# Relaying the slot tables that interleave attention, token and expert work on one core

**Trace summary.** One profiled execution on the slowest core, in us unless ns is written; L12 is line 12 of the kernel. 1 busy time (PEld: TensorE's weight loads), 2 busy tenths in 40 slices (PEclk: granted clock), 3 DMA queues, 4 the chain that ended last, 5 costly groups with the idle time before them and its releaser, 6 DMA issues.

```text
span 702.4 us, 26736 instructions
## 1 busy us (share of the span) xinstructions
PE 656.7 (93%) x11632; PEld 365.4 (52%) x11632; DVE 539.3 (77%) x1068; ACT 477.0 (68%) x1193; POOL 277.7 (40%) x354
## 2 busy tenths in 40 slices
PE   7789999999999999999999999999999999999974
PEld 6436555445645455444555455454554545554652
DVE  5587878788797887878788787878879788787556
ACT  2488785976668755886658775697567866688522
POOL 1143215314662076511953047521665118311173
PEclk9699999999999999999999999999999999999999
DMA  4000000000000000000000000000000000000001
GB/s 165 1 2 3 1 3 2 4 1 3 18 2 2 2 3 18 2 2 2 4 18 2 2 2 18 3 2 2 3 18 1 3 1 4 18 2 3 2 3 32
DMA packets 9428, 6.66 MB, mean 9 GB/s; under 512 B 8672, under 2 KB 8672, under 8 KB 9184
## 3 DMA queue, kind: packets, MB, share of 16 engines
q1 hardware_dynamic: 9312, 4.97, 2.5%
HBM read 2.87 MB, written 2.10 MB: 7 GB/s over the span
## 4 chain that ended last, share of the span: by engine, by line
PE 53%; DVE 21%; ACT 9%; POOL 8%; issue 7%; DMA 0%; SPq 0%; DVEq 0%; ACTq 0%; POOLq 0%
PE s_bank L524 21%; PE s_bank L492 15%; DVE nmax L916 9%; ACT p L792 7%; PE s_bank L612 5%; PE s_bank L687 3%; DVE e2t L1127 3%; POOL y L358 3%; PE s_bank L676 2%; POOL ys L366 2%; PE s_bank L504 2%; DVE st L933 1%; DVE hatt L1112 1%; PE s_bank L534 1%; ACT e1t L843 1%
## 5 line engine op out<-in xcount | busy, mean ns | idle before, releaser
L792 ACT ACTIVATE p<-s_bank,nmax 128x512 f32<-128x512 f32 x512 | 348.2, 691 | 147.4 <-DVE nmax L916 146.3
L916 DVE TENSOR_REDUCE nmax<-s_bank 128x1 f32<-128x512 f32 x512 | 325.6, 681 | 54.1 <-PE s_bank L492 53.7
L492 PE MATMUL s_bank<-kf,g 64*64 64x512 f32 x2048 | 262.6, 599 | 7.1 <-ACT p L792 3.3
L524 PE MATMUL s_bank<-p,woz 64*64 64x256 f32 x4096 | 246.1, 377 | 6.4 <-ACT p L792 3.1
L524 PEld LDWEIGHTS s_bank<-p,woz 64*64 64x64 f32 x4096 | 159.3, 133 | 125.1 <-issue 40.5
L349 POOL TENSOR_TENSOR woz<-cst,rz 128x256 f32<-128x256 f32 x126 | 74.7, 614 | 263.9 <-DVE rz L922 263.9
L492 PEld LDWEIGHTS s_bank<-kf,g 64*64 64x64 f32 x2048 | 72.3, 134 | 100.1 <-issue 48.5
L792 ACT ACTIVATION_READ_ACCUMULATOR p<-s_bank,nmax 128x1 f32 x512 | 105.3, 206 | 0.0
L928 DVE STREAM_TRANSPOSE m<-s_bank 128x512 f32<-128x512 f32 x64 | 45.6, 712 | 22.3 <-PE s_bank L524 22.3
L1220 POOL TENSOR_TENSOR st<-st,power 128x8 f32<-128x8 f32 x24 | 39.6, 1649 | 48.6 <-DVE st L943 48.6
L358 POOL TENSOR_TENSOR y<-y,gt 128x768 f32<-128x768 f32 x28 | 41.3, 1476 | 35.7 <-DVE gt L1096 20.5
(11 more groups left out here) (118 smaller groups left out, 507.0 us busy)
## 6 DMA issues: line engine op xcount, KB each, us to landing
tower_out<-o SPq DMA_DIRECT2D x16, 128.0 KB, 2.8
cst<-consts SPq DMA_DIRECT2D x1, 1070.0 KB, 8.3
e2t<-ids SPq DMA_DIRECT2D x1, 768.0 KB, 5.5
cst<-consts SPq DMA_DIRECT2D x1, 416.0 KB, 6.1
cst<-consts SPq DMA_DIRECT2D x1, 288.0 KB, 3.8
e2t<-ids SPq DMA_DIRECT2D x1, 256.0 KB, 3.3
cst<-consts SPq DMA_DIRECT2D x1, 3.0 KB, 1.6
```

The costliest lines, as they stand in the source:

```text
L492: last = pe.matmul(double[half(q), 512 * r:512 * r + 512], g[half(r), a // 2 % 2, a % 2, first:first + 64], kf[half(r), par, a // 4, :], s ...
L524: last = pe.matmul(bank("PV", i, a)[half(q), 512 * hh:512 * hh + 256], woz[half(r), kept, 2 * mm + hh, :], keys[:, q, :, :], start=(part = ...
L792: nc.scalar.activation(p[:, 8 * kept + c % 8, :], bank("S", i, c - r)[:, 512 * r:512 * r + 512], ACT.Exp, bias=nmax[:, c % 16:c % 16 + 1], ...
L916: nc.vector.tensor_reduce(nmax[:, c % 16:c % 16 + 1], bank("S", i, c - r)[:, 512 * r:512 * r + 512], AX.X, ALU.max, negate=True).then_inc( ...
```

**Starting point.**

- time, median of 3 runs: 701.65 us (701.38 to 705.04)
- span of the profiled execution: 702.4 us
- TensorE (PE) busy: 656.7 us, 93%
- VectorE (DVE) busy: 539.3 us, 77%
- ScalarE (ACT) busy: 477.0 us, 68%
- GpSimd (POOL) busy: 277.7 us, 40%
- granted TensorE clock, mean: 0.988

**Computes.**

```python
h1 = relu(x @ W1 + b1); h2 = h1 @ W2 + b2
h = layernorm(h2) * gamma + beta + 0.1 * (x @ Wres + bres)
# attention: 8 query heads, one key and one value head of 64 rows, 512 positions
xn = layernorm(h)
attn = softmax(q @ k * scale); h = h + concat(attn @ v) @ Wo
# experts: 6, the best 2 of each token are weighted
x2 = layernorm(h)
out = h + sum over the top 2 of 6 experts of weight * mlp3(x2)
```

**Patch.** All five tables get new numbers. GpSimd's tasks, which stood at the numbers of VectorE's, get numbers of their own (OS, LNA_POOL, LN2_POOL, Y_POOL and so on); the two halves of the second token product, one task before, get one slot each (the third number of TOK). The first pair's preparation, which ran through a loop over the slots, is written as plain steps in the same order; its value product moves from slot 20 to slot 38 of the first body. The last turn's two pieces of the value product change places in the tail (FIN1 and FIN2), and three waits are added where the order alone no longer guards the value tile.

```diff
 WARM0, WARM, WARM_T = 14, 10, 12
 
 
-V_FIRST, V_FIRST_ACT = 20, 21
-
-A = {'Q': 10, 'RZ': 7, 'PV': (12, 15), 'MT': 15, 'G': 10}
-
-
-P = {'H1': 5,
- 'H1_ACT': 5,
- 'TOK': (8, 11),
- 'TOK_DVE': 11,
- 'LNA': 11,
- 'SQA': 11,
- 'LNA2': 12,
- 'LNB': 21,
- 'SQB': 23,
- 'LNB2': 27,
- 'T': 31,
- 'T_ACT': (31, 31),
- 'V': 35,
- 'V_ACT': (34, 35)}
-
-
-F = {'FIN': 12,
- 'LN': 13,
- 'SQ': 15,
- 'LN2': 16,
- 'T': 23,
- 'T_ACT': 21,
- 'R': 30,
- 'R_ACT': 30,
- 'L': 33,
- 'GATE': (33, 36, 38, 43, 45, 52, 58),
- 'GATE_ACT': (33, 47),
- 'E1': (36, 45, 51),
- 'E1_ACT': (37, 44, 49),
- 'E2': (40, 46, 55),
- 'E2_DVE': (42, 46, 55),
- 'Y': (57, 60, 63, 63),
- 'Y_DVE': (57, 61, 63, 63)}
-
-
-
-Z = {'FIN': 11,
- 'LN': 11,
- 'SQ': 15,
- 'LN2': 17,
- 'T': 23,
- 'T_ACT': 22,
- 'R': 24,
- 'R_ACT': 23,
- 'L': 24,
- 'GATE': (25, 27, 27, 28, 36, 45, 69),
- 'GATE_ACT': (25, 41),
- 'E1': (40, 47, 49),
- 'E1_ACT': (41, 47, 52),
- 'E2': (55, 56, 63),
- 'Y': (65, 73, 78, 82),
- 'Y_DVE': (70, 71, 74, 76),
- 'E2_ACT': (55, 61, 64)}
-
-
-L = {'FIN0': 63,
- 'FIN1': 11,
- 'FIN2': 9,
- 'LN': 7,
- 'SQ': 0,
- 'LN2': 8,
- 'T': 20,
- 'T_ACT': 0,
- 'R': 31,
- 'R_ACT': 2,
- 'L': 38,
- 'GATE': (17, 20, 21, 24, 28, 34, 52),
- 'GATE_ACT': (11, 57),
- 'E1': (21, 38, 40),
- 'E1_ACT': (11, 19, 19),
- 'E2': (38, 47, 51),
- 'E2_ACT': (18, 37, 58),
- 'YB': (19, 57, 63, 63),
- 'Y': (57, 60, 63, 63),
- 'Y_DVE': (61, 63, 63, 63)}
-
-
-
+V_FIRST, V_FIRST_ACT = 38, 37
+
+
+A = {
+    "Q": 9, "RZ": 7, "PV": (13, 15), "MT": 15, "G": 8, "OS": 6}
+
+
+P = {
+    "H1": 5, "H1_ACT": 5, "TOK": (8, 8, 9), "TOK_DVE": 9, "LNA": 11, "SQA": 11, "LNA2": 13, "LNB": 25,
+    "SQB": 26, "LNB2": 29, "T": 36, "T_ACT": (35, 35), "V": 38, "V_ACT": (37, 37), "LNA_POOL": 11,
+    "LNA2_POOL": 20, "LNB_POOL": 25, "LNB2_POOL": 29}
+
+
+F = {
+    "FIN": 12, "LN": 13, "SQ": 15, "LN2": 16, "T": 23, "T_ACT": 23, "R": 28, "R_ACT": 25, "L": 33,
+    "GATE": (32, 37, 38, 41, 44, 51, 52), "GATE_ACT": (32, 44), "E1": (39, 47, 50), "E1_ACT": (39, 47, 49),
+    "E2": (43, 51, 53), "E2_DVE": (43, 51, 53), "Y": (56, 57, 61, 63), "Y_DVE": (56, 57, 61, 63),
+    "LN_POOL": 11, "LN2_POOL": 18, "Y_POOL": (55, 59, 62, 63)}
+
+
+Z = {
+    "FIN": 9, "LN": 9, "SQ": 23, "LN2": 24, "T": 30, "T_ACT": 28, "R": 32, "R_ACT": 31, "L": 40,
+    "GATE": (40, 54, 59, 62, 63, 64, 67), "GATE_ACT": (45, 70), "E1": (34, 44, 48), "E1_ACT": (39, 42, 52),
+    "E2": (63, 63, 65), "Y": (69, 77, 97, 98), "Y_DVE": (70, 76, 88, 94), "E2_ACT": (66, 67, 69),
+    "LN_POOL": 21, "LN2_POOL": 26, "Y_POOL": (78, 97, 105, 105)}
+
+
+L = {
+    "FIN0": 63, "FIN1": 17, "FIN2": 19, "LN": 16, "SQ": 19, "LN2": 26, "T": 33, "T_ACT": 29, "R": 35,
+    "R_ACT": 30, "L": 40, "GATE": (31, 32, 35, 35, 35, 46, 46), "GATE_ACT": (42, 56), "E1": (35, 37, 40),
+    "E1_ACT": (33, 35, 46), "E2": (45, 45, 46), "E2_ACT": (52, 52, 58), "YB": (46, 49, 56, 56),
+    "Y": (46, 49, 56, 56), "Y_DVE": (48, 59, 61, 63), "LN_POOL": 7, "LN2_POOL": 38,
+    "Y_POOL": (49, 63, 55, 63)}
...
@@ second token product, TensorE
-                if slot == P["TOK"][1]:
-                    pe.wait_ge(h1_sb, kk + 1)
+                if step >= 2:
+                    part = step - 2
+                    if part:
+                        pe.wait_ge(tok_half, kk + 1)
+                    else:
+                        pe.wait_ge(h1_sb, kk + 1)
...
+                    last.then_inc(tok_ps if part else tok_half, 1)
...
@@ TensorE, the next pair's preparation
+                for step in range(4):
+                    if kk > 1 and slot == (P["H1"], *P["TOK"])[step]:
+                        tokens(kk, step)
...
@@ TensorE, fin_part(0) and FIN
+                    pe.wait_ge(v_sb, 2 * i + 2)
...
@@ ScalarE
             def values_out(kk, par, b2):
+                wait(act, fin_ps, kk - 1)
                 act.wait_ge(v_ps, kk + 1)
...
@@ TensorE, the head
+            for step in range(4):
+                tokens(0, step)
+            tokens(1, 0)
...
+            for step in range(1, 4):
+                tokens(1, step)
+            pe.wait_ge(ln_dve[1], 1)
+            warm(WARM, ring[RING - 1])
+            turned(0)
...
@@ GpSimd
-                if slot == P["LNA"]:
+                if slot == P["LNA_POOL"]:
                     centre(0, kk, tok[:, :, 0:C])
-                if slot == P["LNA2"]:
+                if slot == P["LNA2_POOL"]:
                     deviation(0, kk)
...
-                    if slot == f["Y_DVE"][j] and not (last and j % 2):
+                    if slot == f["Y_POOL"][j] and not (last and j % 2):
...
-                    found = at(slot, A["RZ"], i)
-                    if found and (slot >= A["RZ"] or prev) and found != LAST:
+                    found = at(slot, A["OS"], i)
+                    if found and (slot >= A["OS"] or prev) and found != LAST:
                         over_sums(pool, nc.gpsimd, *found)
```

More of the change, by code:

```diff
@@ L149, in prep @@
         for name, first in (("H1", P["H1"]), ("TOK", P["TOK"][0]), ("T", P["T"]), ("V", P["V"])):
-            if slot == first and not (name == "V" and kk == 0) and not (name in ("H1", "TOK") and kk == 1):
+            if slot == first and not (name in ("H1", "TOK") and kk == 1):
                 order.append((name, kk))
@@ L166, in ffn @@
                 order.append(("Y", i, j))
[L168 to L172, removed]
+    order.extend([("H1", 0), ("TOK", 0), ("H1", 1), ("QK",), ("TOK", 1), ("T", 0), ("Q", 0, 0)])
     for i in range(PAIRS):
@@ L185, in ring_order @@
                 order.append(("PV", *found))
+            if i == 0 and slot == V_FIRST:
+                order.append(("V", 0))
             if i + 1 < PAIRS:
                 prep(i + 1, slot)
-            if i == 0 and slot == V_FIRST:
-                order.append(("V", 0))
             if i:
@@ L210, in read_at @@
         return SLOTS * i + 16 * (e - 1) + A["G"] + 1
-    if name == "QK" or name in ("H1", "TOK") and i == 1:
-        return P["T"] - SLOTS
+    if name == "QK" or name in ("H1", "TOK") and i < 2:
+        return i - SLOTS
     if name == "V" and i == 0:
@@ L547, in values, with tokens @@
                 last.then_inc(v_ps, 1)
-            def tokens(kk, slot):
+            def tokens(kk, step):
                 features = feat[:, kk, :]
-                if slot == P["H1"]:
+                if step == 0:
                     pe.wait_ge(feats, 1 if kk < 2 else 2)
@@ L563, in tokens @@
                     last.then_inc(h1_ps, 1)
-                if slot == P["TOK"][0]:
+                if step == 1:
                     free("TOK", kk)
@@ L574, in tokens @@
                                           skip_group_check=True)
-                if slot == P["TOK"][1]:
-                    pe.wait_ge(h1_sb, kk + 1)
-                    double = bank("TOK", kk)
[L578 to L592, removed]
+                if step >= 2:
[4 more added lines that the diff above has]
+                        pe.wait_ge(h1_sb, kk + 1)
+                    double = bank("TOK", kk)
+                    for n in range(4):
+                        for r in range(2):
+                            t = 4 * ((r + part) % 2) + n
+                            for q in range(2):
+                                first = t * 128 + 64 * q
+                                last = pe.matmul(double[half(q), t * 128:t * 128 + C], h1t[half(r), first:first + 64],
+                                                 k("w2")[half(r), :], start=False, stop=(part == 1),
+                                                 skip_group_check=True)
+                    last.then_inc(tok_ps if part else tok_half, 1)
@@ L594, in prep, with turned @@
+            def turned(kk):
+                pe.wait_ge(ln_step[1], LN_STEP[1] * kk + 3)
+                free("T", kk)
+                last = turn_halves(bank("T", kk), lambda t, rows, c: xn[rows, t, :], 8)
+                last.then_inc(t_ps, 1)
             def prep(kk, par, slot):
-                if kk != 1:
-                    tokens(kk, slot)
+                for step in range(4):
+                    if kk > 1 and slot == (P["H1"], *P["TOK"])[step]:
+                        tokens(kk, step)
@@ L597, in prep @@
                 if slot == P["T"]:
[L598 to L602, removed]
+                    turned(kk)
+                if slot == P["V"]:
                     values(kk, par)
@@ L620, in fin_part @@
                 i, par = PAIRS - 1, (PAIRS - 1) % 2
+                if n == 0:
+                    pe.wait_ge(v_sb, 2 * i + 2)
                 pe.wait_ge(mtd, HH * i + HH - 2 + n)
@@ L734, in body @@
                     products(i, slot, True, prev)
+                    if not prev and slot == V_FIRST:
+                        values(0, 0)
                     if nxt:
                         prep(i + 1, 1 - par, slot)
-                    if not prev and slot == V_FIRST:
-                        values(0, 0)
                     if prev:
@@ L752, in _ @@
             pe.wait_ge(load_tok, 16)
[L753 to L767, removed]
```

(63 more changed lines are left out.)

**Effect.** New time over old: 0.9535, so faster.

The kernel takes 669.45 us (median of four runs, 668.29 to 672.91) against 701.51 us before (701.09 to 705.04): a ratio of 0.9535, 95% interval 0.9512 to 0.9558, so 4.6% faster. The span of the profiled execution fell from 702.4 to 671.1 us.

A forecast was written before the change was run, and what follows sets the result against it. TensorE was taken to bound the kernel between head and tail, with only its idle time able to shrink: 701.65 - 6.5 (steady waits) - 1.5 (tail) = 693.6 us, predicted as 694 us, range 685 to 704 us.

The forecast's parts named there:

- TensorE's busy time of about 657 us is a floor: Whole kernel: the change takes away no arithmetic, so only TensorE's idle time can shrink, some 20 us over 540 us.
- 3.05 in 80 us: Steady middle: TensorE's idle time, 80.00 - 76.95 us, taken as all that could shrink, some 20 us over 540 us.
- About half of the 13.4 us of waits back: Steady pairs: four recurring TensorE waits, at query products, scores (two) and second expert product, shrink by 6 to 7 us.
- The reason given for the expert products: Steady pairs: more slots between first and second expert products shorten the second's 2.8 us wait for the first one's eviction.
- Queries read out two slots earlier: Steady pairs: reading queries out at slot 8, before 10, eases query products' 5.0 us wait behind exponentials over six pairs.
- GpSimd's own slots save nothing by themselves: GpSimd's divided weights go ahead of the long norm tasks; no saving by itself, as GpSimd hardly holds TensorE up.
- together about 1.5 us: Tail: part of pair 6's outputs moves there and 0.75 us of the value product is hidden, about 1.5 us together.
- The swapped pieces of the value product: Tail: one piece now runs before the last turn is awaited, which hides its 0.75 us.
- The head keeps its time: Start of the kernel: the head keeps its order and its time, no change.
- The other side: New waits replace old; pair 6's expert work lengthens the tail by 5 us: about 706 us; slower by over 0.5%: 0.17.

**Why the prediction was wrong.**

It forecast 694 us (685 to 704) and the kernel took 669.45: the direction and the kind of saving were right, and the size was four times too small, 8 us forecast against 32 measured.

- **The main cause.** A body is here the time from the first score product of one pair to that of the next, and six of the eight are alike. TensorE sets the time of the steady bodies, and it stalled because the next product's PSUM bank or input wasn't free. The new tables A, P and F, together, take these stalls away: such a body went from 82.55 to 77.14 us against 75.9 us of products at their undisturbed pitch, and the six bodies together are 31.8 us shorter, the whole span 31.3. With the new A, P and F alone, and the tables of the end old, the kernel took 673.77 us and a body 77.13. Parts of the set do less or harm: with A alone new the kernel took 720.57 us, slower than before; with A and P 712.09, slower too; with A and F 687.24, under half of the gain. F alone, P alone and both without A were not run. In the finished set the two slots of the query product and its copy, put back from 9 and 8 to 10 and 10, cost the entire gain (703.31 us), with 2.7 of the 4.4 us of waits of a body ended by that copy. So none of the three could be left out here.
- **"TensorE's busy time of about 657 us is a floor": this step failed.** It fell to 644.7 us with the same 11632 products. The profile shows eight products of 512 columns as 1.04 us busy, but the next group starts after 0.86 us, so short stalls hide in the busy time: 3.4 us a body, beside the 3.2 that show as idle. The room was 6.6 us a body, and not 3.05 in 80 us. Of the 31.8 us gained, 13.0 came out of busy time, where the sum had nothing.
- **"About half of the 13.4 us of waits back": mis-sized.** The forecast was 6.5 us; all went: TensorE's waits from 60 to 600 us fell from 19.2 to 0.3 us. The 13.4 were the four largest; the others, 5.8 us, stood at nothing in the sum. The reason given for the expert products, more slots between the first and the second, holds for one of the three only: the distances were 4, 1 and 4 slots and became 4, 4 and 3. The argument went wait by wait, with a deduction for new waits of the same kind. The waits aren't independent: with the expert products put back, their own wait returned at 2.8 us in six bodies and another of 5.7 us appeared at the copy of the queries, because one product fewer stood between two uses of a bank. One table of a set laid out together can't be priced by the wait next to it.
- **"Queries read out two slots earlier", as the cure of the wait ahead of the query products, was rightly named and wrongly read.** The early slots, put into the old kernel with the rest of table A, cost 2.5 us a body; the late slots, put back into the new one, cost 5.2. The waits of the latter don't stand at the query product but at the value, weighted and score products that want its bank.
- **GpSimd's own slots save nothing by themselves, as GpSimd hardly holds TensorE up: right for the finished set.** With its three norm slots tied to VectorE's again the kernel took 671.08 us and a body 0.2 us less than after. But they aren't harmless: put into the kernel before they made 736.73 us of it, as VectorE then waited 3.78 us a pair for GpSimd at a slot that hadn't moved along. And with A and F new and P old, TensorE did wait for GpSimd, 1.6 us a body.
- **The tail, "together about 1.5 us": not borne out.** From the first score of the last pair to the end it took 114.8 us before and 114.9 after. Pair 7's scores take 63.4 us in place of 68.3, and the rest gave it back: 51.4 us in place of 46.5, part of it at half clock (the granted clock is 0.82 from 640 to 655 us, where TensorE is idle for a sixth of the time; before it was 1.00 from 640 to 690). A single execution doesn't settle 2 or 3 us here: with GpSimd's norm slots tied back the same stretch took 112.0 us, at 0.93 from 640 to 655, and the four executions of the kernel after lie between 668.29 and 672.91. With the old end tables and A new it is 117.4 us, 117.1 with P new too, 117.3 with F and 117.4 with both, so the new end tables repair some 2.5 us that the new A costs there. The swapped pieces of the value product hide nothing: from the end of the last turn to the addition behind it there were 2.69 us before and 3.29 after. The profile names no cause for 0.99 us of these.
- **The head keeps its time: right,** 92.9 us to the first score of pair 1 before and 93.4 after.
- **The other side,** old waits traded for new ones, didn't come about in this set of tables, but it is what single parts of it do: A alone is 2.6% slower, A with P 1.4%, GpSimd's norm slots alone 4.9%.

Not settled is how the two query slots work: by how long the bank is held (2.41 us after, 3.87 with them put back) or by which task follows which in a bank (31 of 63 follow another). The second can do it by itself: with the expert products put back the bank was held about as long as after (2.79 against 2.62 us), and the change of neighbours alone made 0.95 us of wait. A kernel with banks fixed by hand would part these; it wasn't tried.

**What to carry to other kernels.**

Read the room of a TensorE-bound kernel from the starts of its products (pitch when undisturbed times their number against the period), not from its busy share: here 6.6 us a body against 3.2 that showed. Where several in-order engines share a few banks, lay all their tasks out together and judge the set by its time; a part of a good set, tried alone, can be slower than the start, and the failure of the part says nothing of the set. When a task of one engine moves later, look at the slot of its reader on the other engine: one left behind cost 4.9% here.

**What the runs showed that wasn't expected.**

- Two numbers, the slot of a product and that of its copy (10 and 10 for 9 and 8, of 16), are worth 34 us of 670.
- The kernel after runs TensorE at 1.2 us over its product pitch for each body of 77 us, in each of six bodies, with 128x8 power operations of 1.65 us on GpSimd and 86% of VectorE's time busy beside it.
- A wait of 3.78 us on VectorE, which isn't the bottleneck, became 4.7 us on TensorE and a spell of lowered clock behind it, about 6 us a body in all (82.55 to 88.48 us).
